# One embedding table's rows for half of each step's samples: copied one by one by SyncE instead of gathered by GpSimd

**Trace summary.** How to read it: one execution, slowest core, us unless ns; L and a number is a source line. 1 busy time by engine, 2 the same in 40 slices (tenths; PEclk the granted TensorE clock), 3 DMA queues, 4 the chain that set the end, 5 groups by cost and what they waited for, 6 DMA issues and landing times.

```text
span 549.3 us, 8031 instructions
## 1 busy us (share of the span) xinstructions
PE 310.7 (57%) x3370; PEld 226.8 (41%) x3370; DVE 127.0 (23%) x188; ACT 134.7 (25%) x197; POOL 394.4 (72%) x422
## 2 busy tenths in 40 slices
PE   4899957634547327274362554553453732785577
PEld 1333327533436216162261433442243621674466
DVE  5213322222130222220212203202222022232120
ACT  1114443302142114122151022420232221322101
POOL 5777777777777777777777777777777777777720
PEclk9978996775585657775586756857577655795576
DMA  7343323333244322333233332343323432333310
GB/s 205 26 27 27 26 27 29 26 27 26 29 27 27 26 27 26 27 26 26 27 26 25 27 26 26 25 27 26 27 26 26 26 27 27 26 27 27 27 12 2
DMA packets 16325, 16.53 MB, mean 30 GB/s; under 512 B 7835, under 2 KB 9116, under 8 KB 16297
## 3 DMA queue, kind: packets, MB, share of 16 engines
q0 software_dynamic: 13312, 13.66, 32.1%
q1 hardware_dynamic: 2314, 2.41, 1.5%
q10 hardware_dynamic: 684, 0.24, 0.2%
HBM read 16.28 MB, written 0.01 MB: 30 GB/s over the span
## 4 chain that ended last, share of the span: by engine, by line
POOL 70%; issue 25%; PE 2%; DMA 1%; POOLq 1%; DVE 0%; ACT 0%; ACTq 0%; DVEq 0%
POOL rows L262 70%; DMA idx_raw<-in_idx 1%; DMA rows<-in_emb,idx_step 1%; PE ps_gram L375 1%; PE ps_t L402 1%; PE ps_feat L402 0%; PE ps_t L433 0%; POOLq L95 0%; DVE gram_s L695 0%; PE ps_feat L385 0%; PE ps_feat L396 0%; ACT feat L570 0%; POOLq L256 0%; POOLq L266 0%; DVE gram_s L697 0%
## 5 line engine op out<-in xcount | busy, mean ns | idle before, releaser
L262 POOL DMA_INDIRECT rows<-in_emb,idx_step x416 | 392.7, 944 | 130.2 <-issue 130.2
L322 PE MATMUL ps_turn<-ident,rows 128*128 128x128 f32 x182 | 38.9, 350 | 166.0 <-DMA rows<-in_emb,idx_step 160.8
L322 PEld LDWEIGHTS ps_turn<-ident,rows 128*128 128x128 f32 x182 | 24.9, 173 | 180.7 <-issue 169.4
L547 ACT ACTIVATE vecs_st<-ps_turn 128x512 f32<-128x512 f32 (+1 forms) x28 | 25.9, 925 | 211.9 <-PE ps_turn L322 211.6
L547 ACT ACTIVATE vecs_mv<-ps_turn 64x512 f32<-64x512 f32 (+1 forms) x56 | 53.9, 963 | 0.3
L433 PE MATMUL ps_t<-wt_sb,ht_t 128*128 128x256 f32 x128 | 53.2, 587 | 0.0
L353 PE MATMUL ps_gram<-vecs_mv,vecs_st 128*32 128x54 f32 x1792 | 38.1, 266 | 26.3 <-ACT vecs_mv L547 13.3
L685 DVE COPY vecs_st<-ps_turn 128x512 f32<-128x512 f32 x21 | 21.3, 1015 | 116.8 <-PE ps_turn L322 116.8
L353 PEld LDWEIGHTS ps_gram<-vecs_mv,vecs_st 128*32 128x32 f32 x1792 | 35.3, 150 | 30.5 <-issue 15.1
L685 DVE COPY vecs_mv<-ps_turn 64x512 f32<-64x512 f32 x42 | 43.7, 1041 | 0.3
L433 PEld LDWEIGHTS ps_t<-wt_sb,ht_t 128*128 128x128 f32 x128 | 36.0, 295 | 15.5 <-issue 8.5
(11 more groups left out here) (50 smaller groups left out, 240.9 us busy)
## 6 DMA issues: line engine op xcount, KB each, us to landing
rows<-in_emb,idx_step POOLq DMA_INDIRECT x416, 3.4
wt_sb<-in_wt SPq DMA_DIRECT2D x1, 1024.0 KB
wb_sb<-in_wb SPq DMA_DIRECT2D x1, 512.0 KB
wt_sb<-in_wt SPq DMA_DIRECT2D x1, 512.0 KB
idx_raw<-in_idx SPq DMA_DIRECT2D x1, 182.0 KB, 3.3
wt_sb<-in_wt ACTq DMA_DIRECT2D x1, 128.0 KB
x_t<-in_x ACTq DMA_DIRECT2D x1, 104.0 KB
wb_sb<-in_wb SPq DMA_DIRECT2D x1, 64.0 KB
```

The source lines that it names most:

```text
L262: nc.gpsimd.indirect_dma_start(rows[:, t, h * DIM:(h + 1) * DIM], None, emb_rows, bass.IndirectOffsetOnAxis(idx_step[:, c:c + 1], 0)).then ...
L322: turned = nc.tensor.transpose(ps_turn[r % 2][:, j, :], rows[:, first + j, :], ident[:, :])
L547: moved = nc.scalar.activation(to, source, ACT.Copy)
```

**Old kernel.**

| | before |
|---|---|
| time, median of 3 runs | 549.62 us |
| time of the profiled execution | 551.04 us |
| span of the profiled execution | 549.3 us |
| mean granted TensorE clock | 0.702 of full speed |
| GpSimd busy | 394.4 us (72%), 422 instructions |
| TensorE busy | 310.7 us (57%) |
| ScalarE busy | 134.7 us (25%) |
| VectorE busy | 127.0 us (23%) |
| gathers' DMA queue | 13312 packets, 13.66 MB, 32.1% of 16 engines' span |

**Reference program.**

```python
x = relu(dense @ Wb0 + bb0); x = relu(x @ Wb1 + bb1); d = relu(x @ Wb2 + bb2)
sp = emb[arange(26)[None, :], sparse_idx]        # emb: 26 x 12500 x 64, f32
T = concatenate([sp, d[:, None, :]], axis=1)     # 2048 x 27 x 64
Z = einsum('bnd,bmd->bnm', T, T)
li, lj = tril_indices(27, -1)
h = concatenate([d, Z[:, li, lj]], axis=1)
h = relu(h @ Wt0 + bt0); h = relu(h @ Wt1 + bt1)
p = sigmoid(h @ Wt2 + bt2)
```

**Change tried.** For the last table (t = 25) and h = 0, the gather is left out, so GpSimd issues 51 indirect DMAs in each step. SyncE instead loads 32 byte offsets at a time into registers, four times a step, and issues one DMA of 256 bytes for each partition, 128 a step, into the tile `fetched`, which has two sides that alternate from step to step. VectorE computes the offsets at the start, and copies the side into `rows` once in each step, before TensorE turns the last run. VectorE's loop now has two steps in its body.

```diff
+FETCHED = TABLES - 1
+ROW_BYTES = 4 * DIM
+PARTS = 4
+PART = P // PARTS
+
+def gathered(r, h):
+    first, n = RUNS[r]
+    return n - (h == 0 and first + n > FETCHED)
...
+    emb_bytes = emb.rearrange("t v d -> (t v d)").bitcast(U8)
...
+        fetch_at = sb("fetch_at", [PARTS, STEPS * PART], I32)
+        fetched = sb("fetched", [P, 2, DIM])
...
+        def load_places(q, i):
+            _, places = nc.values_load_multi_w_load_instructions(
+                fetch_at[q:q + 1, bass.ds(i * PART, PART)], engines=(mybir.EngineType.SP,),
+                min_val=0, max_val=(TABLES * VOCAB - 1) * ROW_BYTES,
...
+            return places
...
             sp.dma_start(idx_raw[:, 0:STEP_COLS], idx[:, 0:STEP_COLS]).then_inc(idx_loaded, 16)
+            sp.dma_start(fetch_raw[:, :], fetch_idx).then_inc(fetch_idx_loaded, 16)
...
+            sp.wait_ge(fetch_done, 4)
+            with sp.Fori(0, STEPS // 2) as k:
+                for side in range(2):
+                    sp.wait_ge(fetched_moved, k * 2 + (side + 1))
+                    for q in range(PARTS):
+                        places = load_places(q, k * 2 + side)
+                        for j in range(PART):
+                            p = q * PART + j
+                            sp.dma_start(fetched[p:p + 1, side, :].bitcast(U8), emb_bytes[bass.ds(places[j], ROW_BYTES)])\
+                                .then_inc(fetch_landed[side][q // 2], 16)
...
             pool.sem_inc(rows_turned, NR)
+            pool.sem_inc(fetched_moved, 2)
...
-                            for h in range(2):
+                            for h in range(1 if t == FETCHED else 0, 2):
                                 gather(t, h, rows_landed[r])
...
-                        first, n = RUNS[r]
-                        for t in range(first, first + n):
+                        first = RUNS[r][0]
+                        for t in range(first, first + gathered(r, h)):
                             gather(t, h, rows_landed_last[h][r])
...
             def turn(i, r):
-                pe.wait_ge(rows_landed[r], (i + 1) * (32 * n))
+                pe.wait_ge(rows_landed[r], (i + 1) * (16 * (gathered(r, 0) + gathered(r, 1))))
+                if r == NR - 1:
+                    pe.wait_ge(fetched_moved, i + 3)
...
             def turn_last(h, r):
-                pe.wait_ge(rows_landed_last[h][r], 16 * n)
+                pe.wait_ge(rows_landed_last[h][r], 16 * gathered(r, h))
+                if r == NR - 1:
+                    pe.wait_ge(fetched_moved, STEPS + 2)
...
+            def move_fetched(i, side, nth):
+                for q in range(PARTS // 2):
+                    dve.wait_ge(fetch_landed[side][q], nth * (32 * PART))
+                dve.wait_ge(rows_turned, i * NR + NR)
+                nc.vector.tensor_copy(rows[:, FETCHED, 0:DIM], fetched[:, side, :]).then_inc(fetched_moved, 1)
...
             def land(i, spread_run, head, moved):
...
                 relu_top(i - 1, 1)
                 logit(i - 1, 1)
+                moved()
                 spread_run(5)
...
-            with dve.Fori(1, STEPS - 1) as i:
-                step(i)
+            with dve.Fori(0, STEPS // 2 - 1) as k:
+                step(k * 2 + 1, 1, k + 1)
+                step(k * 2 + 2, 0, k + 2)
             last_step()
```

More of the change, by code:

```diff
@@ L34 @@
 I32 = mybir.dt.int32
+U8 = mybir.dt.uint8
 P = 128
@@ L89, in top_row_order, with build @@
     return order
-def build(nc, x, idx, emb, wb0, bb0, wb1, bb1, wb2, bb2, wt0, wt1, bt1, wt2, bt2, out):
+def build(nc, x, idx, fetch_idx, emb, wb0, bb0, wb1, bb1, wb2, bb2, wt0, wt1, bt1, wt2, bt2, out):
     emb_rows = emb.rearrange("t v d -> (t v) d")
+    emb_bytes = emb.rearrange("t v d -> (t v d)").bitcast(U8)
     with ExitStack() as ctx:
@@ L125, in build @@
         idx_step = sb("idx_step", [P, STEP_COLS], I32)
+        fetch_raw = sb("fetch_raw", [PARTS, STEPS * PART], I32)
+        fetch_neg = sb("fetch_neg", [PARTS, STEPS * PART], I32)
+        fetch_at = sb("fetch_at", [PARTS, STEPS * PART], I32)
+        fetched = sb("fetched", [P, 2, DIM])
         x_t = sb("x_t", [DENSE, BATCH])
@@ L164, in build @@
         rows_turned = sem("rows_turned")
+        fetch_idx_loaded = sem("fetch_idx_loaded")
+        fetch_done = sem("fetch_done")
+        fetch_landed = [[sem(f"fetch_landed{side}_{q}") for q in range(PARTS // 2)] for side in range(2)]
+        fetched_moved = sem("fetched_moved")
         b0_summed = sem("b0_summed")
@@ L222, in turned_half @@
                     ps_turn[(h * NR + r) % 2][part, 0:n, :])
+        def load_places(q, i):
+            _, places = nc.values_load_multi_w_load_instructions(
+                fetch_at[q:q + 1, bass.ds(i * PART, PART)], engines=(mybir.EngineType.SP,),
+                min_val=0, max_val=(TABLES * VOCAB - 1) * ROW_BYTES,
+                skip_runtime_bounds_check_because="the indices were clamped to their table on the chip")
+            return places
         block = ctx.enter_context(nc.Block())
@@ L661, in stage @@
                 for r in runs:
-                    dve.wait_ge(rows_landed[r], (i + 1) * (32 * RUNS[r][1]))
+                    dve.wait_ge(rows_landed[r], (i + 1) * (16 * (gathered(r, 0) + gathered(r, 1))))
                 nc.vector.tensor_copy(idx_step[:, lo:hi], idx_row[:, bass.ds(i * STEP_COLS + (STEP_COLS + lo), hi - lo)])\
@@ L713, in stage_head, with land @@
                 stage(i, head_staged, 0, HEAD_COLS, range(HEAD))
-            def land(i, spread_run, head=None):
+            def land(i, spread_run, head, moved):
                 spread_run(1)
@@ L719, in land @@
                 spread_run(3)
-                if head:
-                    head()
+                head()
                 relu_top(i - 1, 1)
                 logit(i - 1, 1)
+                moved()
                 spread_run(5)
@@ L735, in first_step, with step @@
                     bottom_12(c, last=(c == CHUNKS - 1))
+                    if c == CHUNKS - 1:
+                        move_fetched(0, 0, 1)
                     spread(0, 2 * (c - FIRST_CHUNKS) + 3)
                 products(0)
-            def step(i):
-                land(i, lambda r: spread(i, r), lambda: stage_head(i))
+            def step(i, side, nth):
+                land(i, lambda r: spread(i, r), lambda: stage_head(i), lambda: move_fetched(i, side, nth))
                 products(i)
@@ L744, in last_step @@
                 i = STEPS - 1
-                land(i, lambda r: spread_last(0, r))
+                land(i, lambda r: spread_last(0, r), lambda: None, lambda: move_fetched(i, i % 2, STEPS // 2))
                 turn_gram(i, 0)
@@ L773, in _ @@
                                                op0=ALU.max, op1=ALU.add).then_inc(idx_done, 1)
+                if n == 0:
+                    raw, neg, at = fetch_raw[:, :], fetch_neg[:, :], fetch_at[:, :]
+                    dve.wait_ge(fetch_idx_loaded, 16)
+                    nc.vector.tensor_scalar(neg, raw, 0, VOCAB, ALU.is_lt, ALU.mult).then_inc(fetch_done, 1)
+                    dve.wait_ge(fetch_done, 1)
+                    nc.vector.scalar_tensor_tensor(out=raw, in0=raw, scalar=VOCAB - 1, in1=neg,
+                                                   op0=ALU.min, op1=ALU.add).then_inc(fetch_done, 1)
+                    dve.wait_ge(fetch_done, 2)
+                    nc.vector.tensor_scalar(neg, raw, 0, FETCHED * VOCAB, ALU.max, ALU.add).then_inc(fetch_done, 1)
+                    dve.wait_ge(fetch_done, 3)
+                    nc.vector.tensor_scalar(at, neg, ROW_BYTES, None, ALU.mult).then_inc(fetch_done, 1)
             nc.vector.memset(vecs_mv[:, :, :, :], 0.0).then_inc(pads_ready, 1)
@@ L808, in by_step @@
         return np.concatenate([most.take(range(STEPS - 1), at), last.take([STEPS - 1], at)], at)
+    idx = by_step(get("r_sparse_idx"), (4, 0, 1, 3, 5, 2), (1, 0, 2, 3, 5, 4)).reshape(P, STEPS, TABLES, 2)
     arrays = {
         "x": by_step(get("r_dense"), (5, 3, 2, 4, 0, 1), (5, 3, 4, 1, 0, 2)).reshape(DENSE, BATCH),
-        "idx": by_step(get("r_sparse_idx"), (4, 0, 1, 3, 5, 2), (1, 0, 2, 3, 5, 4)).reshape(P, STEPS * STEP_COLS),
+        "idx": idx.reshape(P, STEPS * STEP_COLS),
+        "fetch_idx": np.ascontiguousarray(idx[:, :, FETCHED, 0].reshape(PARTS, PART, STEPS).transpose(0, 2, 1))
+                       .reshape(PARTS, STEPS * PART),
         "emb": get("L0_rec_emb"),
```

**Effect.** The edit saved 1.7% of the run time.

| | before | after |
|---|---|---|
| time, median | 549.74 us (549.27 to 550.63, 4 runs) | 540.61 us (539.79 to 540.83, 4 runs) |
| time of the profiled execution | 551.04 us | 539.79 us |
| its span | 549.3 us | 538.0 us |
| gathers on GpSimd | 416 | 408 |

The medians differ by 9.1 us. The ratio, which is that of the means, is 0.9829, with a 95% interval of 0.9812 to 0.9846; the means differ by 9.4 us.

The account below looks back on a forecast made before the run. The prediction took GpSimd's gathers to bound the kernel: 549.6 us less 8 gathers at 1.25 us, 10.0 us, gives 539.6 us, likeliest 540 us, if SyncE keeps up. The range was 538 to 590 us.

Parts of the forecast that it names:

- its margin for SyncE: On SyncE: 0.50 us allowed per copy with its loads, against issues 0.49 us apart in the trace; margin nearly nothing.
- GpSimd's gathers set the end, at one every 1.25 us.: On GpSimd: gathers bound the kernel almost throughout, each 0.94 us of work and 0.30 us of gap, until 524.30 us.
- Eight gathers less are 10.0 us, to 539.6 us, likeliest 540 us.: On GpSimd: 8 of 416 gathers leave the chain, one a step; 8 x 1.25 = 10.0 us off 549.6 us.
- VectorE's copy and its waits are off the chain.: On VectorE: the copy of fetched rows, one a step, adds nothing to the chain, as VectorE is busy for 23% only.
- A copy with its share of the register loads may cost about what SyncE's issues cost at the start, 0.49 us, so the margin is nearly nothing.: On SyncE: trace issues take 0.39 to 0.51 us, seven in 3.42 us; a one-row copy may be cheaper.
- the slow side: Whole kernel slower by over 0.2%, chance 0.40; example: 0.57 us a copy with load, 73 us a step, ending near 620 us.
- SyncE may take 63.7 us a step, 0.50 us a copy, since that is how long GpSimd's 51 gathers last, and a small lateness is absorbed.: On SyncE: 128 copies and loads must fit in 51 x 1.25 = 63.7 us; two tile sides let it work a step ahead.
- the forecast's limit: On SyncE: at most 63.7 us a step, the length of 51 gathers on GpSimd, or 0.50 us a copy with its loads.
- If SyncE binds, the kernel ends the last fetch plus some 30 us.: At the kernel's end: eight steps of SyncE need 584 us, plus some 30 us of work, ending near 620 us.

**Why the prediction was right about the time, and where its margin for SyncE was wrong.**

The cause of the outcome is the number of gathers on GpSimd: 416 before, 408 after, at 1.25 us each. The kernel went from 549.74 to 540.61 us. With SyncE's copies and their waits taken out, the time stayed at 540.83 us; with the eight gathers put back and everything else of the change kept, it was 550.96 us against 550.58 us before.

- **GpSimd's gathers set the end, at one every 1.25 us.** Right. They still take 945 ns and a gap of 0.30 us after the change. On what such a row means, the Trainium skill, "Perfetto Trace Analysis", section "DMA Instruction — SWDGE (GPSIMD)", says that the profiler's end for such a DMA is when its descriptors are made, not when the data have moved. The trace agrees: 0.94 us busy, and 3.4 us from issue to landing.
- **Eight gathers less are 10.0 us, to 539.6 us, likeliest 540 us.** Right. The last gather starts 9.85 us earlier in the trace, and the medians differ by 9.1 us, with the difference to 10.0 us inside the spread of single runs (539.8 to 540.8 us after, 549.3 to 550.6 us before). The profiled executions differ by more, 11.3 us of span. The last 1.4 us of that is no work saved: the tail behind the last gather's start is 25.0 us before and 23.6 us after (24.6 to 24.9 us in the traces of three other variants, two of them with the same gathers). Of the 1.4 us, 1.2 us are in fourteen matmuls of the top network, first before, then after (start us, us, what):

```profile
542.05 1.28 PE ps_feat L402 x6
543.33 0.43 PE ps_feat L396 x2
543.76 1.08 PE ps_feat L402 x6
```

```profile
531.93 0.71 PE ps_feat L453 x6
532.64 0.22 PE ps_feat L447 x2
532.86 0.67 PE ps_feat L453 x6
```

  TensorE ran them at another granted clock. The stretches that hold them show it, again before and then after (window, us, then busy us and count of PE, PEld, DVE, ACT and POOL, the granted clock, and the DMA share and GB/s):

```profile
542.00:545.00 3.00, 3.00 (x17) 2.97 (x16) 0.12 (x1) 0.05 (x1) 0.00 (x0) 0.58 0.00 0
```

```profile
532.00:534.00 2.00, 2.00 (x17) 1.94 (x16) 0.42 (x1) 0.00 (x0) 0.00 (x0) 1.00 0.00 0
```

  It was 0.58 of full speed before, near the level of 1.2 GHz, and 1.00 after, the level of 2.4 GHz.
- **VectorE's copy and its waits are off the chain.** Right: eight copies of 0.19 us, with no wait in front of them. The reason given, that VectorE is busy for 23% only, does not show it, as a share does not say when; the trace does: behind each move VectorE sat idle for 0.9 to 4.6 us before its next copy.
- **A copy with its share of the register loads may cost about what SyncE's issues cost at the start, 0.49 us, so the margin is nearly nothing.** This term was mis-sized. It measured 0.405 us: 64 ns for the register and 0.34 us for the copy, so SyncE took 51.8 us for the 128 copies of a step (a side of the tile). The forecast said that a one-row copy may be cheaper, but had no row for it and left 40% of the chance on the slow side. That SyncE kept up was a judgement that came true, and not worked out.
- **SyncE may take 63.7 us a step, 0.50 us a copy, since that is how long GpSimd's 51 gathers last, and a small lateness is absorbed.** This step was wrong, and the outcome did not show it. The last step wants its side after only 25 of its 51 gathers, at 483.7 us. From SyncE's start at 6.5 us that is 477.2 / 8 = 59.6 us a side, or 0.47 us a copy, before VectorE has to wait. With 16 more copies a step SyncE took 58.3 us a side, its last copy came at 472.4 us, and the kernel took 540.61 us, the same. With 32 more it needed 64.4 us, only 0.7 us above the forecast's limit. The lateness was absorbed in the middle steps, as the forecast said, but the eighth side came 38.0 us late, where eight times 0.7 us would be 6 us, and the kernel took 564.53 us.
- **If SyncE binds, the kernel ends the last fetch plus some 30 us.** The shape was right, the size short: with 32 more copies a step 42.4 us of work lay behind the last fetch.

What the change uses is 51.8 of 59.6 us a side. Over eight sides that is 62 us ahead, of which SyncE spent 12.7 us waiting for a side to come free; 50 us were left at the end. The exact rate from which the time rises was not tried. By an estimate from the run with 32 more copies it is at most 61.2 us a side: with 42.4 us of work behind the last fetch, a side later than 538.0 - 42.4 = 495.6 us must move the end.

**What to carry to other kernels.**

When one engine's instruction rate is the bound, count the instructions taken off it and multiply by their pitch in the timeline; here that gave the time to 1 us. The question left is whether the engine that takes over the work keeps up, and its deadline is not the mean step: list when each delivery is wanted, as a last step with another order can want its own much sooner. Divide each such time by the number of deliveries due by then, and take the smallest. Where slack decides, load the helper with dummy work until the time moves; here two runs put the limit between 58.3 and 64.4 us a side.

**What the runs showed of the hardware.**

- A 256-byte copy issued by SyncE with its address in a register took 0.225 us of issue and 0.34 us from one to the next, against 0.35 to 0.52 us of issue for each of SyncE's loads of weights and indices at the start, in the same queue. Loading 32 registers from on-chip memory took 2.04 us, and 16 took 1.14 us at the least.
- Each copy added two packets to the queue: 4370 packets against 2322 with the copies left out, 2048 for 1024 copies. The Trainium skill, "DMA: Bandwidth & Descriptors", section "Why a DMA increments its semaphore by 16 and not by 1", says that on SyncE's path only the DMA engines that the transfer uses post an increment, and the issuing sequencer writes the rest of the 16. The count of two agrees, if a copy uses one DMA engine: one data packet and one increment, while VectorE waits for 16 a copy. Which engines a copy used was not looked at.
- 1024 such copies beside the gathers did not slow them: the mean gather was 945 ns in the changed kernel, 944 ns before and 947 ns with the copies left out, and the median from issue to landing stayed at 3.4 us.
- GpSimd's queue ran ahead of its gathers. VectorE staged the next step's first indices until 55.88 us, and the queue's two instructions behind the wait for them follow at 55.90 us, while the first step's 51 gathers were under way until 69.6 us. The chain therefore names VectorE for the gather at 56.16 us, the 41st of the first step, which was not held up: the gap before it is the 0.30 us of its neighbours.

```profile
55.44 0.44 DVE idx_step L714
...
55.90 0.04 POOLq L303
...
55.99 0.02 POOLq L305
```
